# Rows of q and k copied inside SBUF out of dims-first tiles, scales spread by DMA, bias turned by TensorE

**Trace summary.** One profiled execution on the slowest core, in us unless ns is written; L12 is line 12 of the kernel. 1 busy time (PEld: TensorE's weight loads), 2 busy tenths in 40 slices (PEclk: granted clock), 3 DMA queues, 4 the chain that ended last, 5 costly groups with the idle time before them and its releaser, 6 DMA issues.

```text
span 116.9 us, 2281 instructions; the slowest of 8 cores (115.5 to 116.9 us)
## 1 busy us (share of the span) xinstructions
PE 106.6 (91%) x858; PEld 61.7 (53%) x858; DVE 92.2 (79%) x182; ACT 51.8 (44%) x93; POOL 41.8 (36%) x40
## 2 busy tenths in 40 slices
PE   5925989999998999999999699997999999999991
PEld 2402868844443444344444244364555666989980
DVE  5429999999999999999999999999799742203041
ACT  5417675322544332233434224779469853231310
POOL 7664704440634555444329438062000000402200
PEclk9999599999999999999999999999999999999999
DMA  2799677345786255897034940000000000000022
GB/s 62 189 273 330 166 154 205 141 109 134 158 198 218 70 137 152 97 274 234 6 97 76 254 123 0 0 7 7 0 0 6 0 0 0 0 6 0 6 88 91
DMA packets 10691, 11.88 MB, mean 102 GB/s; under 512 B 1368, under 2 KB 6936, under 8 KB 10680
## 3 DMA queue, kind: packets, MB, share of 16 engines
q1 hardware_dynamic: 10680, 11.74, 38.6%
HBM read 9.73 MB, written 1.97 MB: 100 GB/s over the span
## 4 chain that ended last, share of the span: by engine, by line
PE 58%; DVE 26%; issue 7%; DMA 5%; SPq 1%; ACT 1%; DVEq 0%
PE bank L795 24%; PE bank L986 17%; DVE bits L605 6%; DMA xs<-in_x 5%; PE bank L935 4%; DVE W L626 4%; PE bank L884 3%; PE bank L876 3%; PE bank L915 3%; DVE qk_space L635 3%; DVE x_space L578 3%; DVE W L620 2%; PE bank L956 2%; DVE mx L660 2%; PE bank L940 1%
## 5 line engine op out<-in xcount | busy, mean ns | idle before, releaser
L795 PE MATMUL bank<-xT,W 128*128 128x512 f16 x192 | 43.7, 379 | 0.0
L392 POOL TENSOR_TENSOR W<-inter,W 128x512 f16<-128x512 f32 x16 | 22.1, 1384 | 29.2 <-ACT W L468 29.2
L795 PEld LDWEIGHTS bank<-xT,W 128*128 128x128 f16 x192 | 18.7, 98 | 20.7 <-DVE inter L679 0.2
L986 PE MATMUL bank<-W 128*128 128x256 f16 x192 | 24.7, 273 | 0.0
L463 ACT ACTIVATE gel<-bank 128x512 f32<-128x512 f32 x16 | 9.5, 597 | 26.5 <-PE bank L795 26.5
L986 PEld LDWEIGHTS bank<-W 128*128 128x128 f16 x192 | 17.6, 98 | 4.2 <-issue 1.9
L660 DVE TENSOR_REDUCE mx<-bank 128x2 f32<-128x512 f32 (+1 forms) x24 | 15.3, 679 | 0.0
L486 ACT ACTIVATE qk_space<-bank 128x512 f32<-128x512 f32 x24 | 13.1, 595 | 4.5 <-DVE bank L687 4.5
L468 ACT ACTIVATE W<-inter 128x512 f16<-128x512 f32 x16 | 10.0, 625 | 7.0 <-DVE inter L679 6.9
L605 DVE TENSOR_SCALAR bits<-code 128x512 int32<-128x512 int32 x24 | 12.7, 570 | 0.0
L687 DVE TENSOR_TENSOR bank<-bank,mask_sb 128x256 f32<-128x256 f32 (+1 forms) x24 | 11.0, 511 | 1.8 <-PE bank L915 1.7
(11 more groups left out here) (73 smaller groups left out, 105.1 us busy)
## 6 DMA issues: line engine op xcount, KB each, us to landing
code<-in_codes SPq DMA_DIRECT2D x12, 256.0 KB, 6.2
scale<-ws_scales SPq DMA_DIRECT2D x10, 256.0 KB, 6.5
stack<-qk_space SPq DMA_DIRECT2D x4, 256.0 KB, 5.3
w_space<-in_qkv_wT SPq DMA_DIRECT2D x3, 256.0 KB, 6.4
ks<-stack SPq DMA_DIRECT2D x12, 64.0 KB, 2.6
qs<-stack SPq DMA_DIRECT2D x12, 64.0 KB, 2.6
xs<-in_x SPq DMA_DIRECT2D x2, 256.0 KB, 4.5
out<-res SPq DMA_DIRECT2D x4, 128.0 KB, 1.7
```

The costliest lines, as they stand in the source:

```text
L392: nc.gpsimd.tensor_tensor(inter16(n, 1), inter32(n), inter16(n, 0), ALU.subtract).then_inc(inter_low, 1)
L795: last = mm(dst, lhs(a, pl), rhs(a, pr), start=start and n == 0, stop=stop and n == len(terms) - 1, skip_group_check=True)
L986: last = mm(out_sums(s4, tail), inter16(n, pl)[:, s4 // 2, (s4 % 2) * P:(s4 % 2 + 1) * P], W[:, par, pr, cols], start=n == 0 and s4 % 2 == ...
```

**Starting point.**

| | before |
|---|---|
| time, median of 2 runs | 119.14 us (119.1 to 119.18) |
| time of the profiled execution | 118.98 us |
| span of its slowest core (of 115.5 to 116.9) | 116.9 us |
| TensorE matmul busy | 106.6 us, 91% |
| VectorE busy | 92.2 us, 79% |
| ScalarE busy | 51.8 us, 44% |
| GpSimd busy | 41.8 us, 36% |
| chain that ended last | PE 58%, DVE 26%, issue 7%, DMA 5% |
| DMA | 10691 packets, 11.88 MB |

**Reference program.**

```python
def reference(x, qkv_w, qkv_b, out_w, out_b, gate, up, down):   # x: 16 x 256 x 256
    xn = layernorm(x)
    qkv = (xn @ qkv_w.T + qkv_b).reshape(b, t, 3, 16, 16)       # 16 heads of 16 dims
    q, k, v = (heads first)
    q, k = q * emb, k * emb                                     # emb[t, d]: sin and cos
    scores = q @ k.T / 4, causal, softmax
    att = (scores @ v) @ out_w.T + out_b
    # Wg, Wu, Wd: two 4-bit codes in each int32, one scale for 32 columns
    ffn = (gelu(xn @ Wg.T) * (xn @ Wu.T)) @ Wd.T                # hidden width 2048
    return x + att + ffn
```

**Patch.**

- q and k weights are read with heads and dims swapped, so the projected tiles have partition = dim x 8 + head; 24 copies from SBUF to SBUF fill `qs` and `ks`, and the store to DRAM is gone.
- The scales of every slice are spread by a DMA out of SBUF. TensorE's spreading matmuls, `pick` and the copies out of PSUM are gone.
- The bias arrives as one row, GpSimd puts it in the new order, TensorE turns it into columns and ScalarE keeps it.
- Orders: the q weights are loaded ahead of x of sequence 1; VectorE's statistics of sequence 1 come after its work on sequence 0; the low parts of x tiles 2 and 3 move from GpSimd to VectorE; V is kept ahead of the weights of slice 1; `wo`'s low part and x plus bias come behind all low parts of the hidden tiles; the rows of sequence 1 are copied behind codes 4.

```diff
+        def true_head(h):
+            return 2 * (h % (H // 2)) + h // (H // 2)
...
+        def heads_first(w):
+            return w.rearrange("p a (j e) -> p a e j", e=2 * D)
+        def dims_first(w):
+            return w.rearrange("p a (e j) -> p a e j", e=2 * D)
...
-                s0 = ws_scales[0, 0, s, 0, :]
-                src = bass.AP(s0.tensor, s0.offset, [[2 * NW, P // 8], [0, 8], [1, 2 * SW]])
+                rows = P // 16 * SLICES
+                src = sc16[s:rows:SLICES].rearrange("a p n -> a (p n)").unsqueeze(1).broadcast_to([P // 16, 16, 2 * SW])
                 sp.dma_start(scale[:, s % SCALE_SLOTS, :, :].rearrange("p s n -> p (s n)"), src)\
...
-            def store_stack(b, part):
-                sp.dma_start(stack[b, part].rearrange("p f t -> p (f t)"),
-                             qk16[:, b, part, :, :].rearrange("p f t -> p (f t)")).then_inc(stack_out[b][part], 16)
...
-            def load_rows(b, part):
-                for y in range(2):
-                    for copy, x in ((0, 1), (1, 0), (2, 0), (2, 1)) if part == 0 else ((0, 0), (1, 1)):
-                        s0 = stack[b, part, 0, 2 * x + y]
-                        src = bass.AP(s0.tensor, s0.offset, [[4 * T, D], [4 * T * D, H // 2], [1, T]])
-                        rows = slice(y * SIDE + copy * D, y * SIDE + (copy + 1) * D)
-                        sp.dma_start((qs, ks)[x][rows, b, :, :], src).then_inc(stack_in[b], 16)
-            def load_stack(b, part):
-                sp.wait_ge(stack_out[b][part], 16)
-                if (b, part) == (0, 0):
-                    sp.wait_ge(ks_filled, 2)
-                load_rows(b, part)
...
+            def copy_rows(engine, b, part, x, ys=(0, 1)):
+                for y in ys:
+                    for copy in ((1, 2), (0, 2))[x] if part == 0 else (x,):
+                        r0 = y * SIDE + copy * D
+                        engine.dma_start((qs, ks)[x][r0:r0 + D, b, :, :], qk16[:, b, part, 2 * x + y, :])\
+                            .then_inc(rows_in[b], 16)
...
             sp.dma_start(idh[:, :], id_f16).then_inc(idh_in, 16)
+            load_w(0, wqk_loaded[0])
             load_x(1)
-            for third in range(2):
-                cols = slice(third * C, (third + 1) * C)
-                sp.dma_start(wqkv_in[:, :, cols], qkv_wT[:, :, cols]).then_inc(wqk_loaded[third], 16)
+            load_w(1, wqk_loaded[1])
             load_codes(0)
-            sp.dma_start(qb[:, :], qkv_b).then_inc(qb_in, 16)
-            sp.dma_start(emb_sb[:, :], emb).then_inc(emb_in, 16)
-            sp.dma_start(wqkv_in[:, :, 2 * C:3 * C], qkv_wT[:, :, 2 * C:3 * C]).then_inc(wv_loaded, 16)
+            sp.dma_start(bias_in[:, :], qkv_b.rearrange("p f -> (p f)").unsqueeze(0)).then_inc(qb_in, 16)
+            e0 = emb[0]
+            sp.dma_start(emb_sb[:, :], bass.AP(e0.tensor, e0.offset, [[T, D], [0, P // D], [1, T]])).then_inc(emb_in, 16)
+            load_w(2, wv_loaded)
             load_codes(1)
             sp.wait_ge(scale_split, 4)
-            for twin in range(2):
-                sp.dma_start(ws_scales[:, twin].rearrange("a s p n -> a s (p n)"),
-                             sc16[:, :, :].rearrange("r p n -> r (p n)")).then_inc(scales_out, 16)
+            load_scales(0)
+            load_scales(1)
             load_codes(2)
-            sp.dma_start(vb[:, :], v_b.partition_broadcast(P)).then_inc(const_in, 16)
-            sp.dma_start(mask_sb[:, :], masks[:, P:]).then_inc(const_in, 16)
-            sp.wait_ge(scales_out, 2 * 16)
             load_scales(2)
+            sp.dma_start(vb[:, :], v_b.partition_broadcast(P)).then_inc(vb_in, 16)
+            sp.dma_start(mask_q_sb, masks[:, P:2 * P]).then_inc(mask_q_in, 16)
+            sp.wait_ge(qk_high[0], 1)
+            copy_rows(sp, 0, 0, 0)
+            sp.wait_ge(qk_high[0], 2)
+            sp.wait_ge(ks_filled, 2)
+            copy_rows(sp, 0, 0, 1)
+            sp.wait_ge(q_low, 1)
+            copy_rows(sp, 0, 1, 0)
+            sp.wait_ge(k_low, 1)
+            copy_rows(sp, 0, 1, 1)
             load_codes(3)
             load_scales(3)
-            sp.wait_ge(qk_high, 1)
-            store_stack(0, 0)
-            sp.wait_ge(qk_low[0], 2)
-            store_stack(0, 1)
-            load_stack(0, 0)
-            load_stack(0, 1)
+            sp.dma_start(mask_k_sb, masks[:, 2 * P:]).then_inc(mask_k_in, 16)
             load_codes(4)
             load_scales(4)
+            sp.wait_ge(qk_high[1], 1)
+            copy_rows(sp, 1, 0, 0)
+            copy_rows(sp, 1, 0, 1)
+            sp.wait_ge(qk_low, 1)
+            copy_rows(sp, 1, 1, 0)
+            copy_rows(sp, 1, 1, 1)
             load_codes(5)
-            sp.wait_ge(qk_high, 2)
-            store_stack(1, 0)
-            sp.wait_ge(qk_low[1], 1)
-            store_stack(1, 1)
             load_scales(5)
-            load_stack(1, 0)
-            load_stack(1, 1)
             load_codes(6)
             load_scales(6)
             load_codes(7)
             load_scales(7)
-            sp.dma_start(wo_in[:, :, :], out_wT).then_inc(wo_loaded, 16)
+            for y in range(2):
+                for half in range(2):
+                    w0 = out_wT[y * D, half]
+                    src = bass.AP(w0.tensor, w0.offset, [[2 * D * 2 * C, H // 4], [2 * C, D], [1, C]])
+                    sp.dma_start(wo_in[half * SIDE:(half + 1) * SIDE, y, :], src).then_inc(wo_loaded, 16)
             sp.dma_start(ob[:, :], out_b.partition_broadcast(P)).then_inc(ob_in, 16)
             sp.dma_start(idf[:, :], id_f32).then_inc(idf_in, 16)
...
+            def dims_first_bias():
+                pool.wait_ge(qb_in, 16)
+                for x in range(2):
+                    src = bias_in[:, :].rearrange("o (j e x a) -> o x e a j", j=4, x=2, a=2)[:, x]
+                    dst = bias[:, :].rearrange("o (x e a j) -> o x e a j", j=4, x=2, a=2)[:, x]
+                    last = nc.gpsimd.tensor_copy(dst, src)
+                last.then_inc(bias_laid, 1)
...
                 nc.gpsimd.memset(ks[y * SIDE + 32:(y + 1) * SIDE, :, :, :].bitcast(F32), TWO_ONES).then_inc(ks_filled, 1)
                 pool.wait_ge(ks_filled, y + 1)
             rstd_of_x(0)
-            pool.wait_ge(idh_in, 16)
-            for s in range(SPREAD):
-                rows = P // 16 * SLICES
-                nc.gpsimd.tensor_copy(pick[0:rows, s, :].rearrange("p (a k) -> p a k", k=16),
-                                      idh[0:rows, s:rows:SLICES].unsqueeze(2).broadcast_to([rows, P // 16, 16]))\
-                    .then_inc(pick_ready, 1)
+            low_of_x(1)
             split_scales()
-            low_of_x(1)
             rstd_of_x(1)
-            pool.wait_ge(qb_in, 16)
-            nc.gpsimd.tensor_scalar(qbs[:, :], qb[:, :], WSA, None, ALU.mult).then_inc(qb_scaled, 1)
-            low_of_x(2)
-            low_of_x(3)
-            low_of_first_k()
+            dims_first_bias()
+            low_of_first_q()
             for n in range(NTILES):
                 if n == 0:
                     low_of_second_qk()
                 if n >= 1:
                     low_of_inter(n - 1)
-                if n == 13:
-                    pool.wait_ge(wo_high, 1)
-                    nc.gpsimd.tensor_tensor(wo[:, :, 1, :], wo_in[:, :, :], wo[:, :, 0, :], ALU.subtract).then_inc(wo_low, 1)
-                if n == 11:
-                    pool.wait_ge(ob_in, 16)
-                    for tt in range(SUB):
-                        pool.wait_ge(x_low[tt], 1)
-                    nc.gpsimd.tensor_tensor(xs[:, :, :], xs[:, :, :], ob[:, :].unsqueeze(1).broadcast_to([P, SUB, C]),
-                                            ALU.add).then_inc(xres_ready, 1)
             low_of_inter(NTILES - 1)
+            pool.wait_ge(wo_high, 1)
+            nc.gpsimd.tensor_tensor(wo[:, :, 1, :], wo_in[:, :, :], wo[:, :, 0, :], ALU.subtract).then_inc(wo_low, 1)
+            pool.wait_ge(ob_in, 16)
+            for tt in range(SUB):
+                pool.wait_ge(x_low[tt], 1)
+            nc.gpsimd.tensor_tensor(xs[:, :, :], xs[:, :, :], ob[:, :].unsqueeze(1).broadcast_to([P, SUB, C]),
+                                    ALU.add).then_inc(xres_ready, 1)
...
-                nc.scalar.activation(wqkv[:, :, 0, cols], wqkv_in[:, :, cols], ACT.Copy, scale=WSA).then_inc(high, 1)
+                if third < 2:
+                    nc.scalar.activation(dims_first(wqkv[:, :, 0, cols]), heads_first(wqkv_in[:, :, cols]), ACT.Copy,
+                                         scale=WSA).then_inc(high, 1)
+                else:
+                    nc.scalar.activation(wqkv[:, :, 0, cols], wqkv_in[:, :, cols], ACT.Copy, scale=WSA).then_inc(high, 1)
...
-            def high_of_qk(b):
-                act.wait_ge(rope_done[b], 2)
-                nc.scalar.activation(qk16[:, b, 0, :, :], qk[:, b, :, :], ACT.Copy).then_inc(qk_high, 1)
+            def high_of_first_qk(pair):
+                act.wait_ge(rope_done[0], pair + 1)
```

(138 more changed lines are left out.)

**Forecast.** The prediction took VectorE to set the pace where the change acts. From 119.1 us it took 1.2 for the head and 0.9 for the first loop, and added 0.3 for the second loop: 117.3 us, range 115.8 to 119.0.

**After the run.** New time over old: 1.021, so slower.

The kernel after took 121.98 us (median of 11 runs, 120.25 to 122.55) against 119.03 us before (10 runs, 118.75 to 119.18). Its ratio to before is 1.021, with a 95% interval of 1.017 to 1.025: it became slower, clear of noise, and no part of the interval reaches the forecast gain; whether by more than 2% the interval leaves open.

The account below looks back on a forecast made before the run.

Parts of the forecast that it names:

- the removed spreading matmuls: TensorE's head: without the matmuls that spread the scales it alone is free 1 to 2 us earlier, but VectorE follows later.
- The other side: Head: the bias or the scales of slice 0 hold VectorE 3 us, time 120 us; slower by over 2% got 0.05.
- VectorE's head: VectorE's work at the start of the kernel: forecast to gain about 1.2 us, with both engines of the first loop shifting along.
- The waits: VectorE's head: the 2.56 us wait for x of sequence 1 shrinks to about 1.3 us, counted as -1.3.
- Strided weight reads, +0.3: VectorE's head: reading the weights with strides costs 0.3 us more, an estimate from split instructions.
- The two low parts of x: VectorE's head: two low parts of x come over at 0.42 us each, counted as +0.8.
- With V kept first: Head: slice 1's weights took 2.43 us, 1.8 more than their siblings; about 1.0 us of this goes.
- The moved addition: GpSimd's 2.36 us addition leaves the first loop with slow codes and TensorE's wait, -0.9; in the second loop +0.3.
- The round trips through DRAM: Head: they are not what ends last, as TensorE reached the first scores without idling; removal counted as 0.

**Why the prediction was wrong.**

The prediction was 117.3 us, range 115.8 to 119.0, with 5% for slower by over 2%. The kernel took 121.98 us against 119.03 us: it became slower, where a gain was forecast.

**Main cause: TensorE's granted clock.** The change takes the 512-column matmuls that spread the scales off TensorE's head and puts a bias step there: a wait for GpSimd of 1.1 to 1.8 us, then four one-column matmuls of 1.05 us at full clock. Behind that stretch the clock fell to half: on the three low cores of the profiled execution it read 0.50 to 0.51 from 16 to 24 us. In all, 25 of 96 cores had a mean clock of 0.96 or less, with a median span of 120.1 us against 116.5 us for full-clock cores of the same kernel, and none of 416 cores of the kernel before did. The kernel before has falls too, but short ones that are over by 16 us; the long one is new. The slowest core sets the time, so one such core among eight is enough, and 11 of 12 executions had one. With the bias loaded by DMA alone the time was 118.15 us; with matmuls on zeros in both waits 118.73 us; with wait and one-column matmuls added to the kernel before 124.16 us, of which 1.1 us is lost at full clock as well. The wait alone added to before gave 119.39 us, and the changed kernel with the small matmuls put behind the projection of k, where they wait for nothing, 119.68 us: the 3 us take both together. The Trainium skill ("TensorE: Matmul & The Clock Gate", HAM oscillation) describes waits for a DMA between groups of matmuls, after which the next group starts slow. The trace agrees that the group behind started slow (1.46 against 0.84 us for 12 matmuls), but here the wait was for GpSimd, and small matmuls stood inside the quiet stretch.

**The step that failed.** The prediction counted the removed spreading matmuls as 1 to 2 us that TensorE gains, and took what is left of TensorE's head as free because VectorE sets the pace. It priced no idle time. An engine off the path can leave it at full speed and be on it at half: at 0.50 TensorE became the pace of the head, VectorE waited for it, and the loop began (VectorE's third codes) at 29.7 to 30.1 us on those cores instead of 27.2 to 27.5. The rest of their 3.1 to 3.6 us came from 44 to 66 us, where TensorE was busy 22.00 of 22 us and had no idle time in which to catch up.

**The other side was priced through the wrong engine.** "The bias, passed through four engines, holds VectorE for 3 us" named the right part and about the right size, 120 us. On a full-clock core VectorE did not wait for the bias at all; the bias held TensorE, and the clock made the time of it.

**VectorE's head: sign wrong.** Forecast 1.2 us earlier, it was later even at full clock. Two terms were mis-sized.
- The waits: the 2.56 us wait for x of sequence 1 was read on core 0, where it is longest; over the eight cores it is 1.17 to 2.56 us, median 2.0. The waits in its place are 0.89 + 0.73 = 1.62 us on core 0, median 1.7. So 0.94 us was saved on core 0 and 0.3 on the median core, where 1.3 was forecast.
- "Strided weight reads, +0.3": the two low parts take 1.79 + 1.09 = 2.88 us on core 0 (median 2.8) instead of 1.28, so +1.5 to +1.6. Stride and split are about 0.4 us each of q and k (for k 1.09 us in two strided pieces, 0.68 us in one contiguous one); the rest goes with GpSimd's split of the scales, which the new order puts beside the q weights: with contiguous weights the low part for q took 1.47 to 1.55 us on the three cores where GpSimd had begun that split first, and 0.68 to 1.02 us on the five others.
- The two low parts of x cost 0.42 us each, as forecast.
- With V kept first, the weights of slice 1 took 1.29 instead of 2.43 us: 1.1 saved, 1.0 forecast.
- Together the first codes came 2.0 us later (15.3 against 13.3 us, medians of cores; -0.3 + 0.8 + 1.5 by the rows), and the tile loop 0.7 us later (27.3 against 26.6 us, full-clock cores after).

**The moved addition: right.** TensorE's wait of 0.97 us at 67 us is gone, and the codes at 62 us take 0.75 instead of 3.64 us (forecast -0.9 for both; 0.75 us is also what most other codes took, where the prediction put 1.1). In the second loop the codes beside it took 2.43 us, and the stretch from the fourth shifted pair to the first transposed output grew from 16.7 to 17.2 us: +0.5 against +0.3.

**The round trips through DRAM: nearly right.** On core 1 before, TensorE waited 0.33 us for the rows of sequence 0; on the others it did not wait for them, so counting their removal as 0 was close.

Full-clock cores therefore stand at +0.7 - 1.0 + 0.5 = +0.2 us by these rows, and +0.4 us by the medians (116.5 against 116.1 us). The rest of the 3 us is the clock. Why the clock falls on some cores and not on others with the same waits, and why the fall lasts about 10 us on some and 3 to 4 us on others, was not settled.

**What to carry to other kernels.**

When a change takes matmuls off a stretch where TensorE is not the bottleneck, or puts a wait for another engine in front of tiny matmuls, price that stretch at both clock levels (here 0.84 and 1.46 us for the same 12 matmuls), and read the granted clock of every core, since the slowest of eight sets the time. Lay a bias or a permutation out where the data already lies in DRAM, or fill the wait with matmuls on zeros: here thirteen of them gave back 3.25 us. Before moving an elementwise operation, look at what GpSimd does at the new place.

**What the runs showed that was not expected.**

- The same program gives a core at 1.000 or at 0.957, with a wait for the bias of 1.83 us on full-clock cores and on the low core 5 alike: 25 of 96 cores fell to 0.96 or less, 33 kept the full clock.
- The kernel before also falls to the lower clock, on four of the eight profiled cores, for about 3.5 us, and it costs little there: VectorE set the pace and was busy 3.96 of 4 us or more in it, and these cores span 116.4 to 116.9 us against 115.5 to 116.3 us for the others.
- A wait of 1.67 us added to the kernel before (ratio 1.005) and the one-column matmuls of 1.05 us kept in the changed kernel without their wait (ratio 1.001) cost little alone. In one stretch, added to the kernel before, they cost 4.2% by the medians and 4.5% (3.5 to 5.5%) by the ratio.
- Eight passes of one column take 1.05 us at full clock and 1.66 us across the fall, and count as busy time in the profile: busy share alone does not show the quiet stretch.
